# Flamingo gated block on one core: transposed buffers by tile, transposes by pair, and another order of work

**Profiler page.** How to read it: one execution, slowest core, us unless ns; L and a number is a source line. 1 busy time by engine, 2 the same in 40 slices (tenths; PEclk the granted TensorE clock), 3 DMA queues, 4 the chain that set the end, 5 groups by cost and what they waited for, 6 DMA issues and landing times.

```text
span 245.0 us, 2454 instructions
## 1 busy us (share of the span) xinstructions
PE 175.7 (72%) x844; PEld 89.2 (36%) x844; DVE 153.6 (63%) x290; ACT 107.0 (44%) x140; POOL 37.8 (15%) x37
## 2 busy tenths in 40 slices
PE   0920005037762999999029999997999997999794
PEld 0400005012421458444003484443475443467341
DVE  3584599778998737895595087699158572003622
ACT  2363764938255944305971305992212900220300
POOL 1118896590110000001000001000001000000000
PEclk9999999858995899999957999999999999999999
DMA  6999970002136000490922200597400479000552
GB/s 219 379 390 387 370 143 1 0 0 50 36 62 113 0 0 3 87 171 0 211 99 74 43 3 0 98 192 227 86 0 3 82 151 277 7 0 0 104 152 89
DMA packets 54812, 26.40 MB, mean 108 GB/s; under 512 B 47627, under 2 KB 47631, under 8 KB 54799
## 3 DMA queue, kind: packets, MB, share of 16 engines
q1 hardware_dynamic: 54792, 26.24, 41.2%
q10 hardware_dynamic: 8, 0.01, 0.0%
HBM read 11.56 MB, written 4.19 MB: 64 GB/s over the span
## 4 chain that ended last, share of the span: by engine, by line
PE 30%; DVE 21%; issue 21%; ACT 13%; DMA 7%; SPq 3%; POOL 3%; POOLq 0%; ACTq 0%; DVEq 0%
PE bank L828 5%; PE bank L829 5%; PE bank L830 5%; PE bank L839 4%; DVE amax L502 4%; PE bank L795 3%; DMA yT<-yhl 3%; DVE bn L476 2%; DVE x L568 2%; ACT xn L341 2%; PE bank L814 2%; SPq L246 2%; ACT magic L352 2%; ACT xn L369 2%; PE bank L808 2%
## 5 line engine op out<-in xcount | busy, mean ns | idle before, releaser
L839 PE MATMUL bank<-VT_hi,yT 128*128 128x512 f16 x128 | 40.3, 378 | 0.0
L828 PE MATMUL bank<-yT,W_hi 128*128 128x512 f16 x64 | 25.9, 405 | 19.7 <-DVE x L621 10.3
L376 ACT ACTIVATE hT<-bank,b,wdown 128x512 f32<-128x512 f32 x16 | 12.4, 780 | 42.6 <-PE bank L830 42.6
L288 POOL TENSOR_TENSOR root<-ve,minus_half 128x4 f32<-128x4 f32 (+2 forms) x8 | 8.3, 1042 | 134.1 <-DVE ve L483 134.1
L829 PE MATMUL bank<-yT,W_hi 128*128 128x512 f16 x64 | 25.8, 403 | 0.0
L830 PE MATMUL bank<-yT,W_lo 128*128 128x512 f16 x64 | 25.7, 401 | 0.0
L853 PE MATMUL bank<-UT_hi,zT 128*128 128x512 f16 x64 | 24.2, 379 | 2.0 <-DMA zT<-zhl 2.0
L476 DVE BATCH_NORM_STATS2 bn<-x 128x6 f32<-128x512 f32 x32 | 20.8, 683 | 6.9 <-DMA x<-in_x 6.8
L854 PE MATMUL bank<-UT_lo,zT 128*128 128x512 f16 x64 | 24.3, 379 | 0.0
L855 PE MATMUL bank<-UT_hi,zT 128*128 128x512 f16 x64 | 24.3, 379 | 0.0
L839 PE MATMUL bank<-VT_lo,yT 128*128 128x512 f16 x64 | 24.2, 378 | 0.0
(11 more groups left out here) (104 smaller groups left out, 286.9 us busy)
## 6 DMA issues: line engine op xcount, KB each, us to landing
cx<-in_ctx SPq DMA_DIRECT2D x4, 1024.0 KB, 15.3
out<-x SPq DMA_DIRECT2D x16, 256.0 KB, 2.4
x<-in_x SPq DMA_DIRECT2D x3, 1024.0 KB, 10.4
x<-in_x SPq DMA_DIRECT2D x2, 512.0 KB, 3.8
hT<-in_L_ffn_W SPq DMA_DIRECT2D x1, 1024.0 KB, 14.8
yT<-in_L_ffn_V SPq DMA_DIRECT2D x1, 1024.0 KB, 14.3
zT<-in_L_ffn_U SPq DMA_DIRECT2D x4, 256.0 KB, 8.6
xqT<-xq SPq DMA_TRANSPOSE x16, 2.5
```

What stands on the lines that cost most here:

```text
L828: mm(h_bank[e][:, :], W1_hi[:, c, cols], hi[:, c, :], start=(c == 0), stop=False)
L839: last = mm(v_bank[t][:, :], s[:, c, :], m[:, c, :], start=(n == 0), stop=(n == 3 * C - 1))
```

**Timings so far.**

| | before |
|---|---|
| time, median of 3 | 246.73 us |
| profiled execution: its time, its span | 246.93 us, 245.0 us |
| TensorE matmul busy | 175.7 us (72%), 844 matmuls |
| VectorE busy | 153.6 us (63%), 290 instructions |
| ScalarE busy | 107.0 us (44%), 140 instructions |
| GpSimd busy | 37.8 us (15%), 37 instructions |
| DMA | 26.40 MB, 54,812 packets |
| mean granted TensorE clock | 0.944 of full |
| waits of TensorE | 21.0 us for the sum of W1 in the start, 11.3 us for the two maxima, 10.3 us before the hidden products of batch 1 |

**Computes.**

```python
# x, ctx: (4, 512, 512) fp32; U, V: 8 experts of rank 64; W1 (512, 512); W2 (512, 8)
def quant_dequant(x):                       # one scale for the whole tensor
    scale = 448.0 / max(amax(abs(x)), 1e-12)
    return float8_e4m3(clip(x * scale, -448, 448)) / scale
x = x + tanh(g_xattn) * (quant_dequant(layernorm(x)) @ quant_dequant(ctx) + bias)   # bias: the mask row
y = layernorm(x)
h = relu(y @ W1 + b1)
alpha = softmax(h @ W2 + b2)
vx = einsum('krd,bsd->bskr', V, y)
x = x + tanh(g_ffn) * einsum('bsk,bskd->bsd', alpha, einsum('kdr,bskr->bskd', U, vx))
```

**Modification.** The transposed buffers xqT, yT and zT are laid out by tile, and one transposing DMA turns two tiles (for xq of batch 0 still one). The loads come in another order, x in halves of a batch, with all of the context ahead of batches 2 and 3 of x and with W1 behind x. In the start, VectorE takes the context maxima between the statistics of x; the powers of batches 1, 2 and 3 are separate on GpSimd; the mask is added to batches 2 and 3 only when V products have begun. ScalarE scales the context before it normalises batches 2 and 3, sums V after it has scaled x, and lays relu between the scalings of batch 1. TensorE's attention of batch 1 stands before the last two V products of batch 0. On VectorE quantising the context is in two parts around an addition, and the low parts of y are laid between those of z.

```diff
-        xqT = sb("xqT", [P, C, S], F16)
+        xqT = sb("xqT", [P, T, C, P], F16)
-        yT = sb("yT", [P, 2, 2 * C, S], F16)
+        yT = sb("yT", [P, 2, T, 2 * C, P], F16)
-        zT = sb("zT", [P, 2 * E, S], F16)
+        zT = sb("zT", [P, T, 2 * E, P], F16)
...
+            load_x(0)        # each load_x is two DMAs of half a batch
+            load_ctx(0)
+            load_x(1)
+            load_ctx(1)
+            load_ctx(2)
+            load_ctx(3)
+            load_x(2)
+            load_x(3)
+            sp.dma_start(W1_raw[:, :, :], ...)
...
+            def turn_y_pair(b, i):
+                sp.wait_ge(y_hi_ready, T * b + 2 * i + 2)
+                sp.wait_ge(y_lo_ready, T * b + 2 * i + 2)
+                sp.dma_start_transpose(yT[:, b % 2, 2 * i:2 * i + 2].rearrange("p t c s -> p (t c) s"),
+                                       yhl[:, 2 * i:2 * i + 2].rearrange("p t h d -> p (t h d)"))\
+                  .then_inc(y_turned[i], 16)
...
+                turn_z_pair(b, 0)
+                if ahead:
...
+                    turn_y_pair(b + 1, 0)
+                turn_z_pair(b, 1)
+                if ahead:
+                    turn_y_pair(b + 1, 1)
                 store(b)
...
             inverse_root(0, 0, T)
-            add_mask(0, 0, 2)
-            inverse_root(1, T, 3 * T)
-            add_mask(0, 2, T)
-            add_mask(1, 0, 2)
-            inverse_root(2, 3 * T, 4 * T)
-            add_mask(1, 2, T)
-            add_mask(2, 0, T)
-            add_mask(3, 0, T)
+            inverse_root(1, T, 2 * T)
+            add_mask(0, 0, T)
+            add_mask(1, 0, T)
+            inverse_root(2, 2 * T, 3 * T)
             pool.wait_ge(mask_spread, B)
             shift_ctx(0)
+            inverse_root(3, 3 * T, 4 * T)
             shift_ctx(1)
             unshift_ctx(0)
             unshift_ctx(1)
...
+            pool.wait_ge(vy_ready, 1)
+            add_mask(2, 0, T)
+            inverse_root(6, T, 2 * T)
+            inverse_root(7, 2 * T, 3 * T)
+            add_mask(3, 0, T)
...
             norm_x(1, 1)
-            norm_x(1, 2)
-            norm_x(2, 3)
+            act.wait_ge(qscale_ready[1], 2)
+            scale_half(1, 0, 0)
+            scale_half(1, 0, 1)
+            norm_x(2, 2)
+            norm_x(3, 3)
             sum_abs(0, W1_raw[:, :, :], W1_hi)
             act.wait_ge(wscale_ready[0], 1)
             nc.scalar.activation(W1_hi[:, :, :], W1_raw[:, :, :], ACT.Copy, scale=wup[:, 0:1])
-            act.wait_ge(qscale_ready[1], 2)
-            scale_half(1, 0, 0)
-            scale_half(1, 0, 1)
-            sum_abs(1, V_raw, VT_hi)
             act.wait_ge(qscale_ready[0], 2)
             for t in range(T):
                 scale_part(0, 0, slice(t * D, (t + 1) * D))
+            sum_abs(1, V_raw, VT_hi)
...
             scale_half(1, 1, 0)
+            relu_h(0, 0)
             scale_half(1, 1, 1)
+            relu_h(0, 1)
+            scale_half(0, 1, 0)
+            relu_h(0, 2)
+            scale_half(0, 1, 1)
+            relu_h(0, 3)
...
+            half_stats(0, 0)
+            half_stats(0, 1)
             spread_stats(0, T, mv_of_x)
             norms(0, 0, T, mv_of_x, newt_of_x)
             ctx_max(0)
+            half_stats(1, 0)
+            half_stats(1, 1)
+            spread_stats(T, 2 * T, mv_of_x)
             ctx_max(1)
+            norms(1, T, 2 * T, mv_of_x, newt_of_x)
             ctx_max(2)
             ctx_max(3)
             all_max(1)
+            half_stats(2, 0)
+            scales(1)
+            half_stats(2, 1)
+            spread_stats(2 * T, 3 * T, mv_of_x)
+            half_stats(3, 0)
+            norms(2, 2 * T, 3 * T, mv_of_x, newt_of_x)
+            floor_ctx(0)
+            half_stats(3, 1)
+            spread_stats(3 * T, 4 * T, mv_of_x)
+            floor_ctx(1)
+            x_max(0)
+            norms(3, 3 * T, 4 * T, mv_of_x, newt_of_x)
             x_max(1)
             x_max(2)
             x_max(3)
             all_max(0)
-            w1_lo(0)
+            weight_scales(0, 0, 1)
             scales(0)
...
+            # VectorE, batch 0 after the weights
+            shift_ctx(1)
+            unshift_ctx(1)
+            quantise_x(1)
+            softmax_down(0)
+            softmax_up(0)
+            weigh(0, 0)
+            weigh(0, 1)
+            lo_z(0, 0)
+            lo_z(0, 1)
+            for t in range(T):
+                add_attn(1, t)
+                if t:
+                    attn_stats(1, t - 1)
+            attn_stats(1, T - 1)
+            weigh(0, 2)
+            spread_stats(T, 2 * T)
+            weigh(0, 3)
+            norms(6, T, 2 * T)
+            lo_z(0, 2)
+            lo_z(0, 3)
+            lo_y(1, 0)
+            lo_y(1, 1)
+            add_ffn(0, 0)
+            lo_y(1, 2)
+            lo_y(1, 3)
+            add_ffn(0, 1)
+            shift_ctx(2)
+            add_ffn(0, 2)
+            unshift_ctx(2)
...
-                hi, lo = yT[:, b % 2, 0:C, :], yT[:, b % 2, C:2 * C, :]
...
+                    hi, lo = yT[:, b % 2, :, c, :], yT[:, b % 2, :, C + c, :]   # moving operand of hidden
...
             v_products(0, 0, range(6, 12), 0)
             v_products(0, 1, range(0, 10), 6)
-            v_products(0, 2)
-            v_products(0, 3)
             attend(1, 0)
             attend(1, 1)
             attend(1, 2)
-            pe.wait_ge(z_ready, T)
             attend(1, 3)
+            v_products(0, 2)
+            pe.wait_ge(x1_ready, 2 * T)
+            v_products(0, 3)
```

More of the change, by code:

```diff
@@ L81, in gated_block @@
         ones = sb("ones", [1, P])
-        minus_half = sb("minus_half", [P, 2 * T])
+        minus_half = sb("minus_half", [P, T])
+        warm = sb("warm", [P, 512], F16)
         bn = sb("bn", [P, B * T, 6])
@@ L128, in gated_block @@
         sum_at = [bank[6][:, n * P:(n + 1) * P] for n in range(3)]
-        x_loaded = [sem(f"x_loaded{b}") for b in range(B)]
-        x_begun = sem("x_begun")
+        x_loaded = [[sem(f"x_loaded{b}_{h}") for h in range(2)] for b in range(B)]
         ctx_loaded = [sem(f"ctx_loaded{b}") for b in range(B)]
@@ L143, in gated_block @@
         ones_ready = sem("ones_ready")
+        warm_ready = sem("warm_ready")
         ident_ready = sem("ident_ready")
@@ L174, in gated_block @@
         cq_ready = sem("cq_ready")
-        xq_turned = [sem(f"xq_turned{t}") for t in range(T)]
+        xq0_turned = [sem(f"xq0_turned{t}") for t in range(T)]
+        xq_turned = [sem(f"xq_turned{i}") for i in range(2)]
         attn_ready = sem("attn_ready")
@@ L180, in gated_block @@
         y_lo_ready = sem("y_lo_ready")
-        y_turned = [sem(f"y_turned{t}") for t in range(T)]
+        y_turned = [sem(f"y_turned{i}") for i in range(2)]
         h_ready = sem("h_ready")
@@ L190, in gated_block @@
         z_lo_ready = sem("z_lo_ready")
-        z_turned = [sem(f"z_turned{t}") for t in range(T)]
+        z_turned = [sem(f"z_turned{i}") for i in range(2)]
         o_ready = sem("o_ready")
@@ L209, in load_x, with load_ctx @@
             def load_x(b):
[L210 to L219, removed]
+                for h in range(2):
+                    rows = slice(h * S // 2, (h + 1) * S // 2)
+                    g = b * T + 2 * h
+                    sp.dma_start(x[:, g:g + 2, :], x_in[b, rows, :].rearrange("(t p) d -> p t d", p=P))\
+                      .then_inc(x_loaded[b][h], 16)
+            def load_ctx(b):
                 sp.dma_start(cx[:, b, :].rearrange("p (c n) -> p c n", n=D),
                              ctx_in[b].rearrange("(c p) n -> p c n", p=P)).then_inc(ctx_loaded[b], 16)
+            load_x(0)
[6 more added lines that the diff above has]
+            load_x(3)
+            sp.dma_start(W1_raw[:, :, :], W1_in.rearrange("(c p) e -> p c e", p=P)).then_inc(w_loaded[0], 16)
             sp.dma_start(V_raw, V_in.rearrange("k r d -> (k r) d").rearrange("(e p) d -> p e d", p=P))\
@@ L249, in turn_z, with turn_xq_pair @@
-            def turn_z(b):
+            def turn_xq_pair(b, i):
+                sp.wait_ge(xq_ready, T * b + 2 * i + 2)
+                sp.dma_start_transpose(xqT[:, 2 * i:2 * i + 2].rearrange("p t c s -> p (t c) s"),
+                                       xq[:, 2 * i * D:(2 * i + 2) * D]).then_inc(xq_turned[i], 16)
+            def turn_y_pair(b, i):
[4 more added lines that the diff above has]
+                  .then_inc(y_turned[i], 16)
@@ new lines, in turn_z_pair, with store @@
+            def turn_z_pair(b, i):
+                sp.wait_ge(z_hi_ready, T * b + 2 * i + 2)
+                sp.wait_ge(z_lo_ready, T * b + 2 * i + 2)
+                sp.dma_start_transpose(zT[:, 2 * i:2 * i + 2].rearrange("p t c s -> p (t c) s"),
+                                       zhl[:, 2 * i:2 * i + 2].rearrange("p t h q -> p (t h q)"))\
+                  .then_inc(z_turned[i], 16)
+            def store(b):
+                for t in range(T):
+                    sp.wait_ge(result_ready, T * b + t + 1)
```

(214 more changed lines are left out.)

41 lines of the change are left out of this document (13 added, 28 removed).

**Effect.** Run time went up by 3.0%.

The changed kernel takes 254.28 us (median of 4, 253.19 to 255.98) against 246.84 us for the kernel before: a ratio of 1.030, with a 95% interval of 1.023 to 1.037. It is 7.4 us slower, where 12.8 us faster had been forecast.

The account below looks back on a forecast made before the run. VectorE and its suppliers were taken to bound the start, TensorE the steady batches, with a handover between: 246.7 - 10 + 1 - 2.5 - 1.5 = 233.7 us. Predicted 234 us, 8 in 10 between 227 and 242.

Parts of the forecast that it names:

- Start, minus 10 us and 1 back: Before batch 0: last maximum before the x scale ends at 40 us, minus 10; W1 high part before scaling, plus 1.
- Handover to batch 1, minus 2.5 us: From batch 0 to batch 1: the unshift (2.4 us) goes behind the addition, attention moves earlier; net minus 2.5 us.
- the wait for the additions to x: In the handover: the last V products of batch 0 wait for four additions on VectorE, estimated at 4 us.
- Steady batches, minus 1.5 us: In the batches TensorE bounds: pairs halve SyncE's transpose time and shorten waits for yT and zT; minus 1.5 us.
- a pair also lands later than a tile: In the steady batches: later landing of paired transposes, a reason given for taking only minus 1.5 us.
- The additions of batches 2 and 3: In the start: mask additions, one ahead of a root, leave GpSimd; part of the minus 10 us.
- an item of the start only: In the start: the first W1 correction (2.62 us) moves from between maximum and scale; part of the minus 10 us.
- The danger that was named: Hidden products read four runs of 128 columns; at half rate plus 41 us, about 275 us; slower overall 0.09.

**Why the prediction was wrong.**

The main cause of the outcome is that zT came late in every batch. The change turns z by pairs, and in batch 0 lets the second pair stand behind a y pair that is ready 2.6 us later. TensorE waited 20.0 us for zT, where it had waited 2.0, and ran part of the output products behind these waits at the lower clock (6.7 us more in batches 1 to 3). With z turned by tile and ahead of y, and all else of the change kept, the kernel took 240.3 us instead of 254.3; the pair alone, put into the kernel before, made that kernel 14.5 us slower, 261.6 us.

The second cause is GpSimd's mask addition of batch 3, placed right behind the root from which VectorE forms batch 1's norms. The two then run together, and four small operations took 1.2 instead of 0.16 us each. Moving the addition alone gave 247.5 us, 6.8 less. With z by tile and ahead of y, and the addition moved, the kernel took 234.3 us, close to the 234 that had been forecast for the change as it stood. That closeness is partly luck: the start gave 7.3 us where 9 were forecast, and the stretch up to batch 1's hidden products 4.9 where 2.5 were.

Point by point:

- Start, minus 10 us and 1 back: right in mechanism, a little large. The last maximum ended at 41.3 us (40 was forecast, 49.8 before), and the hidden products of batch 0 began 7.4 us earlier.
- Handover to batch 1, minus 2.5 us: wrong in sign as the change stands, plus 3.8 us from batch 0's hidden products to batch 1's. The 10.3 us wait did go, and the wait for the additions to x, put at 4 us, was 2.1, with 1.7 us of lower clock behind it. What was left out is the queue: SyncE serves transposes in program order, and the change puts a y pair between the two z pairs, for which TensorE waited 7.0 us and then ran 2.3 us longer at the lower clock. With both z pairs ahead of both y pairs, and all else as changed, this stretch took 44.3 us instead of 53.0 (2.4 us of that lie ahead of what the order can touch), which is minus 4.9 against the kernel before; so the forecast had undersized what the rest gives.
- Steady batches, minus 1.5 us: this is the step that failed. They measured plus 12.8 us, and with z turned by tile in the same order, 12.0 of these were gone. The mask addition has its share in the same waits: moved alone, it took 6.7 off. The prediction counted a transpose as SyncE time, which pairs were to halve, and let "a pair also lands later than a tile" off with a share of 1.5 us. Neither half holds. SyncE took 1.95 us to issue a pair of z tiles (median) where one tile took 1.24, so little was saved, and SyncE had not been the limit. And the first output product had been fed by tile 0 alone: with the pair it waits for tile 1, whose low part VectorE finished 1.9 us after tile 0's, and for a landing 1.2 to 1.6 us longer. In the kernel before, tile 0 of zT arrived with little to spare (two of the four batches waited for it, 2.0 us in all), so nearly all of the lateness was TensorE's.
- The lower clock was not in the sum. In the steady batches it took 6.7 us on the output products and gave 2.5 back at the hidden ones.
- The additions of batches 2 and 3 were said to be taken off GpSimd. They are moved, and where those of batch 3 land they collide with VectorE. The trace of before had the sign of it: a W1 correction with both inputs in SBUF took 2.62 us beside a GpSimd operation of 2.34 and 0.74 us alone, and was read as an item of the start only. The Trainium skill, SBUF — State Buffer, "Who interferes with whom", states the rule: a VectorE instruction with two SBUF inputs contends with a GpSimd instruction that reads SBUF. The runs agree: 1.2 us beside the additions, 0.16 us with them moved. By the same section, a VectorE instruction with at most one SBUF input, outside its two-port modes, does not contend. The trace agrees: in the kernel before, the norm operations with an input in PSUM took 0.16 to 0.17 us beside the same additions, at 28.7 us.
- The danger that was named, four runs of 128 columns read at half the rate, did not come: the starts of the hidden products still stand 0.216 us apart.

Two things stay open. One is how the 20 us that the two edits give back divide in any one run. Z by tile and first gave 14.0 us alone, the moved addition 6.8 (7.8 by its five lowest runs of ten), both 20.0, close to a sum. But single runs of a kernel scatter: the one with the moved addition alone ran from 243.9 to 250.3 us. The other is which waits of TensorE are followed by the lower clock.

**What to carry to other kernels.**

Before merging transfers, ask which consumer starts on the first piece and how much slack that piece has: a merged transfer is complete with its last part, and where the first was just in time, the producer's spacing between parts plus the longer landing become waits. On a queue served in order, put what is needed next ahead of what merely becomes ready in the same stretch. When work leaves a crowded stretch, look at what the other engine does where it lands, and give each new wait of TensorE its cost at the lower clock too.

**What the runs showed of the hardware.**

A transpose of 4 or of 8 blocks of 128 by 128 took SyncE 1.24 to 1.28 us to issue; one of 16 blocks took 1.95 us for z and 2.4 us for y (medians of the changed kernel; 1.8 us for z in the kernel before with z by pair). From issue to landing the medians were 2.5 us for 4 blocks, 3.2 to 3.3 for 8 and 4.4 to 4.8 for 16. So two of 8 cost 2.5 us of issue and one of 16 about 2 to 2.4.

An idle stretch of TensorE of 2.8 us already had a price in one place (12.14 instead of 10.52 us for the 48 products behind it, batch 2 of the kernel after), and none in another (10.52 us behind 2.77 us, batch 1 with the mask addition moved). Behind a wait of 2.1 us in batch 0, twelve products took 4.29 us in one profile and 2.60 in another. Behind the waits of 6.7 to 7.1 us for zT it was paid each time. Changes of the same size in the schedule thus moved the time by more, or less, than the wait itself.
